# Attention scores from three bfloat16 parts in place of two float32r parts, and a lead that turns raw rows

**Trace summary.** The page is one execution under the profiler, slowest core; times in us unless marked ns, Lnnn a source line. Parts: engine busy times, 40 slices in busy tenths (PEclk is TensorE's granted clock), DMA queues, the critical chain, the costliest instruction groups (busy, mean ns, idle before and its releaser), DMA issues.

```text
span 1040.7 us, 19811 instructions
## 1 busy us (share of the span) xinstructions
PE 919.9 (88%) x6623; PEld 488.8 (47%) x6623; DVE 488.9 (47%) x1657; ACT 680.1 (65%) x957; POOL 160.3 (15%) x183
## 2 busy tenths in 40 slices
PE   3289999999999999999999999799999987999990
PEld 1123232333333333333332334477878777888880
DVE  6805326264363453453411315576777746742334
ACT  1078989888888888888888985435253443545560
POOL 3000000000000000000000020000060606677541
PEclk9589999999999999999999999899898989999996
DMA  5330331402302302302911500000010244568877
GB/s 164 77 106 2 117 99 64 151 2 93 124 0 91 124 0 91 124 0 101 299 34 50 165 1 1 1 1 2 2 40 5 70 142 124 180 198 275 281 259 242
DMA packets 65021, 101.46 MB, mean 97 GB/s; under 512 B 8094, under 2 KB 43814, under 8 KB 64938
## 3 DMA queue, kind: packets, MB, share of 16 engines
q1 hardware_dynamic: 59378, 90.50, 27.4%
q0 software_dynamic: 4320, 8.53, 2.3%
q10 hardware_dynamic: 1248, 1.45, 0.6%
HBM read 57.72 MB, written 47.86 MB: 101 GB/s over the span
## 4 chain that ended last, share of the span: by engine, by line
PE 61%; DVE 12%; ACT 10%; issue 8%; DMA 4%; SPq 2%; ACTq 1%; DVEq 0%; POOL 0%; POOLq 0%
PE ps L1627 18%; PE ps L1613 14%; ACT prob L1384 6%; PE ps L1758 3%; PE ps L1743 3%; PE ps L1580 2%; PE ps L1727 2%; PE ps L1577 2%; PE ps L1851 2%; PE ps L1816 2%; PE ps L1504 2%; PE ps L1526 2%; DMA rr<-xrows 1%; DVE st L1135 1%; PE ps L1722 1%
## 5 line engine op out<-in xcount | busy, mean ns | idle before, releaser
L1384 ACT ACTIVATE prob<-ps 128x1024 f32<-128x1024 f32 x512 | 495.7, 1023 | 109.2 <-PE ps L1613 102.0
L1627 PE MATMUL ps<-prob,V_st 128*32 128x512 f32 x2048 | 274.7, 609 | 0.0
L1613 PE MATMUL ps<-QK_st 32*128 32x512 f32 x1024 | 205.5, 500 | 27.3 <-ACT prob L1384 13.8
L1613 PEld LDWEIGHTS ps<-QK_st 32*128 32x128 f32 x1024 | 79.5, 183 | 174.7 <-ACT prob L1384 136.7
L783 POOL COPY V_st<-VG 128x256 f32<-128x256 f32 (+1 forms) x16 | 7.1, 444 | 551.2 <-PE ps L1627 537.2
L843 POOL DMA_INDIRECT yrows<-prob,home_int x71 | 70.1, 987 | 44.7 <-DVE home_int L1211 24.6
L835 POOL DMA_INDIRECT xrows<-xrow,idx x64 | 63.6, 993 | 78.3 <-DVE idx L1312 59.8
L1627 PEld LDWEIGHTS ps<-prob,V_st 128*32 128x32 f32 x2048 | 40.4, 108 | 63.2 <-issue 63.0
L1071 DVE RECIPROCAL rden<-ps 128x16 f32<-128x16 f32 x32 | 8.2, 255 | 124.1 <-PE ps L1669 124.1
L1401 ACT ACTIVATE V_st<-ps 128x256 f32<-128x256 f32 (+1 forms) x46 | 15.4, 335 | 55.0 <-PE ps L1734 55.0
L925 DVE TENSOR_TENSOR front<-ps,bqkvg 128x256 f32<-128x256 f32 x28 | 11.9, 423 | 74.5 <-PE ps L1526 72.9
(11 more groups left out here) (327 smaller groups left out, 1297.5 us busy)
## 6 DMA issues: line engine op xcount, KB each, us to landing
xrows<-pad SPq DMA_DIRECT2D x8, 2376.0 KB, 9.5
QK_st<-packed_weights SPq DMA_DIRECT2D x24, 578.0 KB, 4.5
QK_st<-qk_rows SPq DMA_DIRECT2D x124, 96.0 KB
front<-packed_weights SPq DMA_DIRECT2D x15, 578.0 KB, 5.0
qk_rows<-split SPq DMA_DIRECT2D x12, 512.0 KB, 3.3
packed_weights<-in_w SPq DMA_DIRECT2D x2, 2048.0 KB
prob<-yrows SPq DMA_DIRECT2D x8, 512.0 KB, 7.3
tg<-packed_weights SPq DMA_DIRECT2D x7, 578.0 KB, 4.1
```

Source lines behind the costliest of these rows:

```text
L1384: act.activation(prob[:, n % PROBS], S[:, n % 2], ACT.Exp).then_inc(probs_ready, 1)
L1613: mm = pe.matmul(S[:, n % 2, j], K_st[rows, i, kt * P:(kt + 1) * P], Q_st[rows, i, qh * HN:(qh + 1) * HN], start=True, stop=True)
L1627: mm = pe.matmul(O[VW * j:VW * (j + 1), qh], V_st[:, i, kt, j], prob[:, (2 * slot + j // 2) % PROBS, j % 2], start=(kt == 0), stop=(kt == ...
```

**Starting point.**

- time, median of 3 (range): 1040.54 us (1040.16 to 1041.07)
- profiled execution, its own time: 1042.47 us
- its span: 1040.7 us
- TensorE busy: 919.9 us (88%)
- ScalarE busy: 680.1 us (65%)
- VectorE busy: 488.9 us (47%)
- exponentials of the scores, ScalarE busy: 495.7 us, 512 instructions
- ScalarE idle before these exponentials: 109.2 us, 102.0 us of it for score matmuls
- granted TensorE clock, 78 to 500 us: 1.00
- busy from 180 to 300 us: TensorE / ScalarE / VectorE: 116.07 / 102.44 / 48.75 us

**Reference program.**

```python
x = layernorm(x)                                # per row, 128 numbers
Q, gate, K, V = x @ Wq + bq, ..., x @ Wk + bk, x @ Wv + bv
Q, K = rmsnorm(Q, qn_w), rmsnorm(K, kn_w)       # per head: 16 heads of 8
scores = einsum('bhqd,bhkd->bhqk', Q, K) / sqrt(8)
attn = softmax(scores)                          # 4 x 16 x 1024 x 1024
out = einsum('bhqk,bhkd->bhqd', attn, V) * sigmoid(gate)
```

**Change tried.** Three bfloat16 parts replace the two parts with cut mantissas, so six products replace three, a head takes 48 rows plus 3 shift rows, and a head's row group grows from 32 to 64 partitions. Two heads now stand side by side, and the four heads of a slot lie in two layers along the free dimension. VectorE makes the parts with two more operations per tensor. In the lead, TensorE turns the raw rows, the mean is taken out of the weights (`centred`), and the row's scale is applied when the bias is added; constants are awaited in smaller groups. The reciprocal root takes 9 steps in place of 11.

```diff
-SPLITS = 2
-PRODUCTS = 3
-HROWS = 32
+SPLITS = 3
+PRODUCTS = 6
+HROWS = 64
...
-            QK_st = pb("QK_st", [P, 2, 2, N], F22)
+            QK_st = pb("QK_st", [P, 2, 2, HG // 2, N], BF16)
...
                     for j in range(2):
-                        rows = slice(HROWS * (2 * pair + j), HROWS * (2 * pair + j + 1))
-                        mm = pe.matmul(S[:, n % 2, j], K_st[rows, i, kt * P:(kt + 1) * P], Q_st[rows, i, qh * HN:(qh + 1) * HN],
+                        rows = slice(HROWS * j, HROWS * (j + 1))
+                        mm = pe.matmul(S[:, n % 2, j], K_st[rows, i, pair, kt * P:(kt + 1) * P], Q_st[rows, i, pair, qh * HN:(qh + 1) * HN],
                                        start=True, stop=True)
...
-                        f.did(v.tensor_scalar(split[:, 0, a].bitcast(I32), ps[:, k].bitcast(I32), HIGH_BITS, None, ALU.bitwise_and))
-                        v.tensor_tensor(split[:, 1, a], ps[:, k], split[:, 0, a], ALU.subtract).then_inc(free[k], 1)
+                        if self.name == "lead":
+                            v.wait_ge(lead_high, 2 * self.hp + a + 1)
+                        else:
+                            f.did(v.tensor_copy(split[:, 0, a], ps[:, k]))
+                        f.wait()
+                        v.tensor_tensor(left, ps[:, k], split[:, 0, a], ALU.subtract).then_inc(free[k], 1)
+                        self.was_read("qk"[a])
+                        f.did(v.tensor_copy(split[:, 1, a], left))
+                        f.go(v.tensor_tensor(split[:, 2, a], left, split[:, 1, a], ALU.subtract))
...
-                eng.dma_start(rows[0, :, 0:2], part[:, 0, 0].unsqueeze(1).to_broadcast([part.shape[0], 2, HN])).then_inc(done, 16)
-                eng.dma_start(rows[0, :, 2], part[:, 1, 0]).then_inc(done, 16)
-                eng.dma_start(rows[1, :, 0:2], part[:, 0:2, 1]).then_inc(done, 16)
-                eng.dma_start(rows[1, :, 2], part[:, 0, 1]).then_inc(done, 16)
+                for first, end, s in ((0, 3, 0), (3, 5, 1), (5, 6, 2)):
+                    eng.dma_start(rows[0, :, first:end], part[:, s, 0].unsqueeze(1).to_broadcast([part.shape[0], end - first, HN])).then_inc(done, 16)
+                for first, end in ((0, 3), (3, 5), (5, 6)):
+                    eng.dma_start(rows[1, :, first:end], part[:, 0:end - first, 1]).then_inc(done, 16)
...
                     def project(self, u):
...
-                        pe.matmul(ps[:, k, 0:W0], self.front["xnT"][:, u * P:(u + 1) * P], wqkvg[:], start=True, stop=True).then_inc(full[k], 1)
+                        pe.matmul(ps[:, k, 0:W0], self.front["xnT"][:, u * P:(u + 1) * P], centred, start=True, stop=True).then_inc(full[k], 1)
...
+                        pe.matmul(ps[:, k, 0:W0], one_over_d, wqkvg[:], start=True, stop=True).then_inc(full[k], 1)
+                        pe.wait_ge(x_first, 16)
                         for half in both:
-                            half.x_transpose()
+                            half.transposed("xT", lambda t: X[:, half.hp * HT + t])
```

More of the change, by code:

```diff
@@ L11 @@
 I32 = mybir.dt.int32
-F22 = mybir.dt.float32r
-HIGH_BITS = -4096
 ALU = mybir.AluOpType
@@ L42 @@
 LOADS = 16 * 2 * HG
-STORES = 16 * 2 * 2
+STORES = 16 * 2 * 3
 H1, DK = 8, 16
@@ L55 @@
 RSQRT_MAGIC = float(0x5F3759DF)
+ROOT_SERIES = (0.7235390878186373, 0.8288194372362971, 0.716321496373199, 0.6910453468623964)
 AT = {"xT": (2,), "attT": (2,), "m0": (3, 4), "wo": (5, 6), "m1": (7, 8), "m2": (9, 10), "m3": (11, 12), "x1T": (13,), "oT0": (14,),
@@ L274, in at @@
         return bank, (i - first) * per[bank] + n
-RSQRT_STEPS = 11
+RSQRT_STEPS = 9
 LN_STEPS = 4 + 3 + 3 + 1 + RSQRT_STEPS
@@ L284, in rsqrt, with spread @@
     s.did(v.tensor_scalar(out.bitcast(I32), half.bitcast(I32), -1.0, RSQRT_MAGIC, ALU.mult, ALU.add))
[L285 to L291, removed]
+    s.did(v.tensor_tensor(t, out, out, ALU.mult))
+    s.did(v.scalar_tensor_tensor(t, t, -1.0, x, ALU.mult, ALU.mult))
+    s.did(v.tensor_scalar(half, t, 1.0, ROOT_SERIES[0], ALU.add, ALU.mult))
+    for constant in ROOT_SERIES[1:4]:
+        s.did(v.scalar_tensor_tensor(t, half if constant == ROOT_SERIES[1] else t, constant, half, ALU.add, ALU.mult))
+    s.did(v.scalar_tensor_tensor(out, t, 1.0, out, ALU.add, ALU.mult))
+def spread(v, s, x, st, w, halves=1):
     v.memset(w[:, 6], 0.0)
@@ L306, in layernorm @@
     s.did(v.tensor_tensor(w[:, 0], w[:, 3], w[:, 4], ALU.add))
+def layernorm(v, s, out, x, st, w, ready):
+    spread(v, s, x, st, w)
     rsqrt(v, s, w[:, 5], w[:, 0], w[:, 1], w[:, 2])
[L308 to L312, removed]
+    for t in range(HT):
+        ins = v.tensor_scalar(out[:, t], x[:, t], w[:, 6, t:t + 1], w[:, 5, t:t + 1], ALU.subtract, ALU.mult)
+    ins.then_inc(ready, 1)
 def build(nc, x, w_qkvg, b_qkvg, qn_w, kn_w, w_o0, b_o0, w_gates, u_gates, b_gates, w_h, u_h, b_h, c_in,
@@ L322, in sem @@
             return ctx.enter_context(nc.semaphore(name))
[L325 to L327 removed]
+        qk_dram = nc.dram_tensor("qk_rows", (B, 2, P, PRODUCTS, N), BF16, kind="Internal").ap()
+        shift_dram = nc.dram_tensor("shift_splits", (SPLITS, HG * TB, P), BF16, kind="Internal").ap()
         xrows = nc.dram_tensor("xrows", (XROWS, ROW), F32, kind="Internal").ap()
@@ L376, in build @@
                   ("shrink", B - 1, B, 0, 1, 1)]
-        banks.phase("lead", 0, 1, [("xT0", 6), ("xT1", 7)] + [(f"m{u}{hp}", u) for hp in range(2) for u in range(HT)] +
+        banks.phase("lead", 0, 1, [("xT0", 6), ("xT1", 7), ("wm0", 4)] + [(f"m{u}{hp}", u) for hp in range(2) for u in range(HT)] +
                     [("q0", 4), ("k0", 5), ("q1", 6), ("k1", 7)])
@@ L435, in build @@
         stored = sem("stored"); pad_ready = sem("pad_ready"); homes = sem("homes"); filled = sem("filled")
-        FRONT_STEPS = LN_STEPS + 3 + RSQRT_STEPS + 1 + 2 + 2
-        LEAD_STEPS = HT + LN_STEPS + 2 + 1 + RSQRT_STEPS + 2 + 4 + 4 + LN_STEPS
+        FRONT_STEPS = LN_STEPS + 3 + RSQRT_STEPS + 1 + 6 + 2
+        LEAD_STEPS = HT + LN_STEPS + 2 + 1 + RSQRT_STEPS + 2 + 8 + 4 + LN_STEPS
         POST_STEPS = 1 + LN_STEPS + 1 + 2
-        CONST_LOADS, ACT_LOADS = 11, 6
+        CONST_LOADS, ACT_LOADS = 9, 5
         LATE_LOADS = 13
@@ L469, in build @@
             sq = front[:, 4 * HN:6 * HN].rearrange("p (t d) -> p t d", t=HT)
-            split = pb("split", [P, SPLITS, 2, HN])[:]
+            split_all = pb("split", [P, 4 * HN])[:]
+            split = split_all[:, 0:SPLITS * HN].bitcast(BF16).rearrange("p (s a q) -> p s a q", s=SPLITS, a=2)
             VG = pb("VG", [P, NT, D + H0])
@@ L486, in build @@
             ones_full = pb("ones", [P, 2, N])
-            ones = ones_full[0:SPLITS]
+            ones = ones_full[0:SPLITS].bitcast(BF16).rearrange("p i (s n) -> p i s n", n=N)
             bound = pb("bound", [P, 1])
@@ L491, in build @@
             shift = pb("shift", [HG * TB, P])
-            shift_split = pb("shift_split", [HG * TB, SPLITS, P])
-            FRONT = dict(xn=xn, xnT=xnT, qk=qk, sq=sq, split=split, rr=rr[:], st=stF[:], w=wF[:], gexp=gexp[:, 0])
+            shift_split = pb("shift_split", [HG * TB, SPLITS, P], BF16)
+            FRONT = dict(xn=xn, xnT=xnT, qk=qk, sq=sq, split=split, left=split_all[:, SPLITS * HN:], rr=rr[:], st=stF[:], w=wF[:], gexp=gexp[:, 0])
             POST = dict(att=att_static[:], attT=attT[:], x1n=x1n[:], st=st[:], w=work[:], tg=tg[:])
@@ L506, in cut @@
                 return part.rearrange(f"p ({names}) -> p {names}", **{n: k for n, k in zip("abc", shape)})
-            FRONT2 = dict(xn=cut(0, (HT, D)), xnT=cut(1, (HN,)), qk=cut(2, (HT, 2 * D)), sq=cut(4, (HT, 2 * D)), split=cut(12, (SPLITS, 2, HN)),
+            FRONT2 = dict(xn=cut(0, (HT, D)), xnT=cut(1, (HN,)), qk=cut(2, (HT, 2 * D)), sq=cut(4, (HT, 2 * D)), split=cut(12, (SPLITS, 2, HN), BF16), left=cut(15, (HN,)),
                           st=st[:], w=work[:], gexp=gexp[:, 1])
             BOTH = dict(rr=cut(6, (4, 2, 2 * H0 * HT)), w=cut(8, (7, 2 * HT)), st=cut(9, (2 * HT, 6)))
+            one_over_d, centred = cut(10, (P,)), cut(11, (W0,))
             POST0 = dict(POST, tg=front[:, 3 * HN:6 * HN].rearrange("p (g q) -> p g q", g=3))
@@ L565, in build @@
             carry = on_top(VG[:], 2 * (2 * HT - 1) * H1 * VW, [P, B, G1 * HG, VW])
-            oT1 = on_top(split, 0, [P, 2, 2, G1, P])
-            on_raw = on_top(split, 2 * HN, [P, 2, HT, D])
+            oT1 = on_top(split_all, 0, [P, 2, 2, G1, P])
+            on_raw = on_top(split_all, 2 * HN, [P, 2, HT, D])
             sq1 = on_top(ones_full[:], 0, [P, 2, HT, D])
@@ L650, in _ @@
                 sp.dma_start(X[:, 0:TB], x[0:N].rearrange("(t p) d -> p t d", p=P)).then_inc(x_first, 16)
-                loads = ((const_sb, consts), (wqkvg, w_qkvg), (c0, c_in), (bg3, b_gates), (ug3, u_gates))
+                sp.dma_start(const_sb[:, 0:P], consts[:, 0:P]).then_inc(first_const, 16)
+                sp.dma_start(wqkvg[:], w_qkvg).then_inc(first_const, 16)
```

(85 more changed lines are left out.)

13 lines of the change are left out of this document (4 added, 9 removed).

**Outcome.** Run time went down by 2.7%.

The changed kernel takes 1013.69 us (median of 4 runs, 1011.74 to 1015.22) against 1040.80 us before (4 runs on the same chip, 1040.16 to 1044.94): a ratio of 0.973, 95% interval 0.9698 to 0.9763, or 27.1 us. The profiled execution has a span of 1009.9 us against 1040.7 us.

What follows compares the result with a forecast made beforehand. The prediction took TensorE to set the attention's pace, with scores filling what values and side jobs leave. From 1040.5 us it took 44 us for attention and 3 us for the lead: about 993, forecast 990 us, range 970 to 1014 us.

Steps and rivals of the forecast that it cites:

- TensorE sets the pace of the attention, and its scores are on the path: Attention: ScalarE needs 1.94 us of a 2.27 us slot and waits the rest, nearly all for score matmuls on TensorE.
- A bfloat16 column is cheaper: 0.25 us for 512 columns, where a float32r pair takes 0.43 us: Score matmuls: 0.48 ns a bfloat16 column, from matmuls of 64 and 8 columns, gives 0.25 us against 0.43 us.
- 512 bfloat16 columns take 0.25 us, so that a slot's two pairs take 0.50 us and two slots 4.26 us: Attention slots: 1.63 + 0.50 = 2.13 us each when nothing else ends last; two fall from 4.60 to about 4.26 us.
- All 256 slots gain alike, more where side jobs are shorter: Whole attention: 0.17 us a slot, 256 times, saves 44 us, up to 55 us where side jobs are shorter.
- VectorE is under half busy, so the longer split costs nothing there: Steady stretch of the attention: the split's extra VectorE operations were put at no cost.
- The lead gives 3 us net: Before the first exponential: raw rows save some 4 us, more split operations and stores give part back; 3 us net.
- The part behind the attention stays as it is: Everything after the last exponential: no change in time was forecast.
- The strongest way to the other side, lost four-way overlap, near 1087 us: Attention scores: pairs cost 0.43 us without four-way overlap, 0.19 us more a slot; slower by over 0.2% had chance 0.10.

**Why the prediction was right in its direction and range, and high in its gain.**

The forecast was 990 us, 970 to 1014 us, faster with a chance of 0.87. Measured were 1013.69 us against 1040.80 us: faster, 0.3 us inside the upper edge of the range. The main cause of the gain is that the score matmuls are cheaper in bfloat16 than in float32r. With two heads of 64 partitions at a time in both kernels, the exponentials ran from first to last in 584.7 us with float32r scores and in 561.6 us with bfloat16 scores. Before the change it was 581.2 us. About 20 of the 27 us lie there; 5.5 to 7.7 us by the medians are the shorter reciprocal root, which the forecast had put at nothing. That the range held is luck: with the old root put back, the changed kernel took 1020.41 us, outside it. An unforeseen gain made up for one that was reckoned too high.

In what follows a slot is 128 keys against 512 queries for four heads: two pairs of score matmuls, two exponentials and the value matmuls, with mostly one side job of TensorE between. In the stretch that the forecast was reckoned from, the side jobs are products for the gates.

- *TensorE sets the pace of the attention, and its scores are on the path.* Right. TensorE's busy time in the attention fell by 30.5 us and the stage by 19.6 us, with ScalarE's work nearly unchanged (503.8 and 501.5 us). Streaming half of the columns took another 21.0 us off.
- *A bfloat16 column is cheaper: 0.25 us for 512 columns, where a float32r pair takes 0.43 us.* This step compared unlike things: the 0.43 us hold a fixed part, the 0.25 us do not. With float32r in groups of 64 partitions, one pair behind a wait took 0.43 us up to the values and two in a row 0.67 us, so a further pair adds 0.24 us and 0.19 us are paid once. In bfloat16 it is 0.32 and 0.54 us: 0.22 us a pair and 0.10 us once. The columns are nearly as dear in either format; the fixed part was halved, as was the mean weight load, from 183 to 93 ns. That the weight load is the fixed part fits these numbers, but no run changed it alone.
- *512 bfloat16 columns take 0.25 us, so that a slot's two pairs take 0.50 us and two slots 4.26 us.* The stream was over-sized and the sum under-sized. Two pairs stream in 0.22 us each, but on top of them comes the fixed 0.10 us, which was the same with 256 columns as with 512, and the 0.54 us were the same with 32 partitions as with 64. A slot's scores take 0.54 us, or 0.59 us where the second pair waits for its bank, and two slots 4.37 us. Over 256 slots that is (4.60 - 4.37) / 2 x 256 = 29 us, not 44. This is the first term that was mis-sized.
- *All 256 slots gain alike, more where side jobs are shorter.* No: the stage gave 19.6 us where the gain of the slots with gate products would give 29. TensorE's busy time did fall by 30.5 us, but its idle time in the stage rose by 10.9 us, from 21.7 to 32.6 us. Most of that are waits for an exponential, 13.8 us (28 times) before and 22.9 us (47 times) after: there ScalarE ends last, and a cheaper score matmul gives nothing. Two waits are new on the chain: a gate job behind the split of k on VectorE, 0.42 us in each of four passes, and the loading of the next q and k at the end of the second pass, 1.04 us of ScalarE's time. This is read from one trace of each kernel; no run took these waits away.
- *VectorE is under half busy, so the longer split costs nothing there.* Wrong by an estimated 4 x 0.42 = 1.7 us, the waits of the item above: four operations for each tensor in place of two put the split on the chain, with 0.70 + 0.70 + 0.44 us of q's ahead of k's, though VectorE was busy for only 228 of 563 us. A small busy share does not keep one step off the path.
- *The lead gives 3 us net.* Between the two profiled executions it gave 1.1 us, but the start of the first exponential varies: 52.5, 52.6 and 53.5 us in three executions with the new lead, 54.6 and 55.3 us in two with the old, 2.1 us in the mean. In the profiled pair the first projection starts at 12.0 instead of 15.5 us and VectorE's first split operation at 31.3 instead of 35.3 us, 4 us earlier; then the longer split and six stores instead of four gave most of it back, and the second half's stores are issued from 39.4 instead of 41.1 us, only 1.6 us earlier.
- *The part behind the attention stays as it is.* This step failed, as the change does touch that part. The layer norms and head norms of the second layer call the same reciprocal root, and it lost two of its eleven steps. Put back alone, the old root made the changed kernel 7.7 us slower by the medians (3.4 us in that part between two traces whose clock fell in both); put alone into the kernel before, the new one made it 5.5 us faster. VectorE rows of that part show 8 roots on 128x8 numbers and 4 on 128x64, with steps of about 0.20 us and 0.26 us: 2 x (8 x 0.20 + 4 x 0.26) = 5.3 us, an estimate of what was on the path. The profiled executions differ by 10.1 us there, an estimated 4 us of it because the clock of the one before fell in two stretches (means of 0.68 and 0.76) and that of the one after did not. An execution of the changed kernel with scores over 32 partitions, which has the new root, had both falls again (0.79 and 0.76), so the clock is not the root's doing.
- *The strongest way to the other side, lost four-way overlap, near 1087 us.* It was overrated. With float32r and two heads at a time the stage grew by 3.5 us. The overlap before was spoilt in every second slot by the wait for a bank (0.43 and 0.91 us in turn, 0.67 us in the mean), and two float32r pairs of 64 partitions in a row take 0.67 us too.

**What to carry to other kernels.**

Price a matmul in the order in which it stands, and split the price into what each column costs and what is paid once: here a difference that looked like dearer columns was mostly the fixed part. Before counting on an overlap or mourning it, check in the trace in how many slots it happens. And when a shared helper is part of a diff, follow it to all of its callers: here the two steps that it lost were worth about a fifth of the gain, in a stage that the change was not about.

**What the runs showed of the hardware.**

Two float32r matmuls side by side in groups of 64 partitions, 512 columns each, took 0.43 us up to the values when they stood alone behind a wait, as did four in groups of 32 partitions that started together; two pairs of 64 in a row took 0.67 us. In bfloat16 a pair alone took 0.32 us, and the group's height made no difference to two in a row: 0.54 and 0.59 us a slot with 32 as with 64 partitions.

From these spacings a part that is paid once comes out at 0.10 us in bfloat16 and 0.19 us in float32r, near the 93 and 183 ns of a weight load; its mechanism is not shown. The Trainium skill, "TensorEngine Tiling (Array Packing)", section "Key Properties", says that changing the tiling mode drains TensorE. The bfloat16 runs fit that too, as the value matmuls use four column groups of 32, and no run takes the change of mode away. But the step from 64-row groups to the same value matmuls leaves 0.19 us in float32r, twice that of bfloat16, so the drain alone doesn't explain it.
